# Softmax normalisation of a local attention once per two slots, with four places for the exponents

## The edit

The exponents and row sums get four places, one for each slot of a block; the exponents' tile moves into the unused last quarter of `q_buf`. DVE computes the reciprocals of two groups in one instruction, in odd slots only. POOL scales two groups in one instruction of 512 columns, in even slots only. The counts that ACT, POOL and PE wait for follow.

```diff
--- before.py
+++ after.py
@@ -165,9 +165,9 @@
         v_tokens = sb("v_tokens", [P, 2, INNER])
         v_moved = sb("v_moved", [P, 2, 3, INNER // 2])
         neg_max = sb("neg_max", [P, 2, 4])
-        row_sum = sb("row_sum", [P, 2, 4])
-        inv_sum = sb("inv_sum", [P, 2, 4])
-        exps = sb("exps", [P, 2, 4, KT])
+        row_sum = sb("row_sum", [P, SLOTS, 4])
+        inv_sum = sb("inv_sum", [P, DUO, 2 * 4])
+        exps = q_buf[:, 3 * PAIRS * P:4 * PAIRS * P].rearrange("p (a j k) -> p a j k", a=SLOTS, j=4)
         probs = sb("probs", [P, 4, 4, KT])
         start_place = sb("start_place", [P, 2 * TOKENS])
         attn_T = sb("attn_T", [P, PAIRS, TOKENS])
@@ -556,12 +556,13 @@
             def normed_probs(it, nominal, u, s, K):
 
                 if in_body(nominal, u, s, WEIGH):
-                    G, g = K - WEIGH, (s - WEIGH) % SLOTS
-                    pool.wait_ge(inv_sum_ready, G + 1)
-                    after(pool, pT_ready, (G - 4) // DUO + 1)
-                    pool.tensor_tensor(probs[:, g, :, :], exps[:, g % 2, :, :],
-                                       inv_sum[:, g % 2, :].rearrange("p (j k) -> p j k", k=1)
-                                       .to_broadcast([P, 4, KT]), ALU.mult).then_inc(probs_ready, 1)
+                    pair, g = (K - WEIGH) // DUO, (s - WEIGH) % SLOTS - 1
+                    pool.wait_ge(inv_sum_ready, pair + 1)
+                    after(pool, pT_ready, pair - 1)
+                    pool.tensor_tensor(probs[:, g:g + DUO, :, :].rearrange("p a j k -> p (a j) k"),
+                                       exps[:, g:g + DUO, :, :].rearrange("p a j k -> p (a j) k"),
+                                       inv_sum[:, g // DUO, :].rearrange("p (j k) -> p j k", k=1)
+                                       .to_broadcast([P, 2 * 4, KT]), ALU.mult).then_inc(probs_ready, 1)
 
             def inverse_norms(it, nominal, u, s):
 
@@ -608,7 +609,6 @@
 
             def odd_slot(it, nominal, u, s, K):
 
-                normed_probs(it, nominal, u, s, K)
                 if s == 1:
                     next_low(it, nominal, u)
                 if (u, s) == (2, 1):
@@ -762,11 +762,11 @@
                 if in_body(nominal, u, s, SCORE):
                     G = K - SCORE
                     act.wait_ge(neg_max_ready, G + 1)
-                    after(act, probs_ready, G - 1)
+                    after(act, probs_ready, G // DUO - 1)
                     for j in range(4):
-                        last = act.activation(exps[:, s % 2, j, :], ps[:, scores_bank(s), j * KT:(j + 1) * KT], ACT.Exp,
+                        last = act.activation(exps[:, s, j, :], ps[:, scores_bank(s), j * KT:(j + 1) * KT], ACT.Exp,
                                               bias=neg_max[:, s % 2, j:j + 1],
-                                              accum_out=row_sum[:, s % 2, j:j + 1])
+                                              accum_out=row_sum[:, s, j:j + 1])
                     last.then_inc(exp_ready, 1)
 
             def values_out(it, nominal, u, s):
@@ -1003,7 +1003,8 @@
 
                 if in_body(nominal, u, s, SCORE):
                     dve.wait_ge(exp_ready, K - SCORE + 1)
-                    dve.reciprocal(inv_sum[:, s % 2, :], row_sum[:, s % 2, :]).then_inc(inv_sum_ready, 1)
+                    dve.reciprocal(inv_sum[:, s // DUO, :], row_sum[:, s - 1:s + 1, :].rearrange("p a j -> p (a j)")
+                                   ).then_inc(inv_sum_ready, 1)
 
             def chunk(it, u, s, K):
 
@@ -1120,7 +1121,6 @@
                 if t2 is not None and (u, s) == (1, 0):
                     hidden(t2, 1)
                 cosine_product(it, nominal, u, s, K)
-                inverse_sums(it, nominal, u, s, K)
                 norm_floor(it, nominal, u, s, K)
                 rotary_sum(it, nominal, u, s, K)
                 if t1 is not None and (u, s) == (3, 2):
@@ -1437,7 +1437,7 @@
 
                 if in_body(nominal, u, s, TURN_P):
                     G = K - TURN_P
-                    pe.wait_ge(probs_ready, G + 1)
+                    pe.wait_ge(probs_ready, G // DUO + 1)
                     after(pe, pT_kept, G // DUO)
                     for side in range(DUO):
                         for j in range(2):
```

## The program it belongs to

```python
def attn_layer(x, Wqkv, qs, ksc, Wo):
    q, k, v = jnp.split(x @ Wqkv, 3, -1)         # split into heads
    ...
    q = l2norm(q) * qs
    k = l2norm(k) * ksc
    q = q * cos * scale + rotate_half(q) * sin * scale
    k = k * cos * inv + rotate_half(k) * sin * inv
    out = local_attention(q, k, v)
    return out.transpose(0, 2, 1, 3).reshape(b, n, INNER) @ Wo

def local_attention(q, k, v):
    ...
    sim = jnp.einsum('bhwie,bhwje->bhwij', bq, bk2) * QK_SCALE
    sim = jnp.where(mask, -jnp.finfo(sim.dtype).max, sim)
    attn = jax.nn.softmax(sim, -1)
    out = jnp.einsum('bhwij,bhwje->bhwie', attn, bv2)
```

## Where the time went without the edit

| what | value |
|---|---|
| median of 3 runs | 1761.36 us (1758.24 to 1767.63) |
| the profiled execution | 1760.59 us, its span 1758.8 us |
| PE busy | 1616.6 us (92%) |
| DVE busy | 1459.0 us (83%) |
| ACT busy | 1359.4 us (77%) |
| POOL busy | 1327.1 us (75%) |
| chain that ended last | PE 52%, DVE 14%, issue 13%, ACT 11%, POOL 6% |

### One profiled run, no edit

How to read it: one execution, slowest core, us unless ns; L and a number is a source line. 1 busy time by engine, 2 the same in 40 slices (tenths; PEclk the granted TensorE clock), 3 DMA queues, 4 the chain that set the end, 5 groups by cost and what they waited for, 6 DMA issues and landing times.

```text
span 1758.8 us, 78319 instructions
## 1 busy us (share of the span) xinstructions
PE 1616.6 (92%) x30202; PEld 1140.1 (65%) x30202; DVE 1459.0 (83%) x3464; ACT 1359.4 (77%) x4742; POOL 1327.1 (75%) x1263
## 2 busy tenths in 40 slices
PE   5689999999999999899999999999999999989987
PEld 4566666666666666666666666666666666667664
DVE  8788887887988888878879788888798798888864
ACT  3387877877878878778788688787797887887872
POOL 2499878787788788787887787887878877868750
PEclk9799999999999999999999999999999999999999
DMA  4122222222222222222222222222222222222221
GB/s 117 26 70 56 64 62 53 60 75 63 58 64 60 53 69 68 64 53 59 63 53 73 66 63 52 57 63 72 66 57 63 54 50 68 56 57 56 51 47 34
DMA packets 205153, 106.19 MB, mean 60 GB/s; under 512 B 33910, under 2 KB 202356, under 8 KB 204788
## 3 DMA queue, kind: packets, MB, share of 16 engines
q1 hardware_dynamic: 202676, 100.14, 23.5%
q10 hardware_dynamic: 2112, 1.05, 0.2%
HBM read 18.38 MB, written 1.05 MB: 11 GB/s over the span
## 4 chain that ended last, share of the span: by engine, by line
PE 52%; DVE 14%; issue 13%; ACT 11%; POOL 6%; SPq 4%; DMA 1%; DVEq 0%; ACTq 0%; POOLq 0%
PE ps L1521 15%; PE ps L1533 7%; PE ps L1409 6%; PE ps L1458 6%; PE ps L1378 5%; PE ps L1573 3%; ACT exps L767 3%; POOL inv_norm L571 3%; PE ps L1445 3%; PE ps L1552 2%; DVE sin_part L1023 2%; POOL rotated L580 2%; PE ps L1369 2%; ACT L741 2%; ACT L740 2%
## 5 line engine op out<-in xcount | busy, mean ns | idle before, releaser
L571 POOL TENSOR_TENSOR inv_norm<-norm_floored,minus_half 128x16 f32<-128x16 f32 x192 | 557.1, 2902 | 274.9 <-DVE norm_floored L1041 267.1
L767 ACT ACTIVATE exps<-ps,neg_max 128x64 f32<-128x64 f32 x1536 | 465.5, 323 | 112.2 <-DVE neg_max L1000 105.3
L580 POOL TENSOR_TENSOR rotated<-rotated,inv_norm 128x512 f32<-128x512 f32 x384 | 401.1, 1045 | 0.1
L767 ACT ACTIVATION_READ_ACCUMULATOR exps<-ps,neg_max 128x1 f32 x1536 | 328.0, 214 | 0.0
L1521 PE MATMUL ps<-wqkv_high,shifted_low 128*128 128x512 f32 x576 | 309.2, 537 | 19.1 <-DVE rotated L1061 17.4
L1023 DVE TENSOR_TENSOR sin_part<-ps,rot 128x256 f32<-128x256 f32 x768 | 286.6, 415 | 5.7 <-ACT squares L799 5.0
L562 POOL TENSOR_TENSOR probs<-exps,inv_sum 128x256 f32<-128x256 f32 x384 | 236.0, 615 | 72.6 <-DVE inv_sum L1006 72.6
L1458 PEld LDWEIGHTS ps<-const,rotated 128*128 128x128 f32 x1536 | 191.0, 141 | 137.8 <-issue 90.8
L799 ACT ACTIVATE squares<-ps 128x512 f32<-128x512 f32 x384 | 239.2, 623 | 38.6 <-PE ps L1521 29.9
L1052 DVE TENSOR_TENSOR ps<-ps,rot 128x512 f32<-128x512 f32 x384 | 264.3, 688 | 0.0
L1061 DVE TENSOR_TENSOR rotated<-ps,sin_part 128x512 f32<-128x512 f32 x384 | 260.8, 679 | 0.4 <-issue 0.3
(11 more groups left out here) (180 smaller groups left out, 2753.1 us busy)
## 6 DMA issues: line engine op xcount, KB each, us to landing
v_moved<-v_tokens SPq DMA_DIRECT2D x768, 64.0 KB, 2.1
v_moved<-v_tokens SPq DMA_DIRECT2D x764, 32.0 KB, 1.9
wqkv_raw<-in_L_ffn_Wqkv_dram SPq DMA_DIRECT2D x48, 192.0 KB, 2.6
wo_sb<-in_L_ffn_Wo_dram SPq DMA_DIRECT2D x6, 512.0 KB
shifted<-stream SPq DMA_DIRECT2D x24, 128.0 KB, 2.3
shifted<-stream SPq DMA_DIRECT2D x24, 127.8 KB, 2.4
w_sb<-in_L_ffn_W_dram SPq DMA_DIRECT2D x6, 341.0 KB
x_tok<-in_x_dram ACTq DMA_DIRECT2D x4, 256.0 KB, 5.2
```

Source lines behind the costliest of these rows:

```text
L571: pool.tensor_tensor(inv_norm[:, n, :], norm2_floored[:, n, :], minus_half[:, :], ALU.pow).then_inc(inv_norm_ready, 1)
L580: pool.tensor_tensor(rotated[:, cs, :].rearrange("p (h d) -> p h d", h=8), rotated[:, cs, :].rearrange("p (h d) -> p h d", h=8), inv_norm[ ...
L767: last = act.activation(exps[:, s % 2, j, :], ps[:, scores_bank(s), j * KT:(j + 1) * KT], ACT.Exp, bias=neg_max[:, s % 2, j:j + 1], accum_ ...
```

## Forecast, written ahead of the run

It took the kernel there as bound by several engines in turn, PE carrying 52% of the chain of waits, DVE 14%, ACT 11%, POOL 6%. Terms -5 -3 +1 = -7 us, less noise in the before time, gave 1753 us, range 1740 to 1766.

## On the chip

The kernel now needs 0.86% less time.

The changed kernel takes 1746.4 us (median of 6 runs, 1741.73 to 1750.51), the kernel before 1761.13 us (median of 6 runs, 1758.24 to 1767.63). The ratio is 0.9914, with a 95% interval of 0.989 to 0.9939: 14.7 us faster. In the profiled executions the span falls from 1758.8 to 1745.4 us.

The account below looks back on a forecast made before the run.

Parts of the forecast that it names:

- the sum: Whole kernel: -5 for reciprocals, -3 for exponent waits, +1 for later scaled chunks, together -7 us.
- put down to noise: Time before the change: noise in it was taken off beyond the -7 us, with no size given, placing the forecast at 1753.
- where the long waits for exponents lie: DVE's 83 us of exponent waits in 61 places: the longer ones seemed to be in odd slots, which keep their wait.
- PE's wait for the rotary sum: PE waits for it only 17.4 us in all, claimed to bound what an earlier sum gives back.
- Behind the Gelu: Even slots after the Gelu: 0.32 us wait, 23 turns give 7 us, 3 counted since DVE next waits for ACT or PE.
- The reciprocals: DVE, even slots: 192 dropped at 0.08 us, at most 15 us; 5 us counted, DVE setting the pace in about a third.
- a scaling twice as wide saves POOL time: POOL: about 1.1 us instead of 1.23 us; 192 x 0.15 = 29 us less, off the path.
- the 1 us charged: Even slots' rotated chunk scaled about 0.5 us later; PE's loads wait for POOL only 14.4 us, so 1 us charged.
- The prediction's rival: Later scaled chunk delays PE 0.1 us or more per slot pair, costing 19 us, about 1772 us; slower by over 0.5%: 0.11.

## Afterwards

### Why the time came out at 1746 us, and where the prediction was right and wrong

The prediction was 1753 us within 1740 to 1766; measured were 1746.4 us against 1761.13, ratio 0.9914 (0.989 to 0.9939). The direction and the range held. The reasons did so only in part: the sum gave 7 us, another 1.4 us were put down to noise without a figure that shows it, and 15 us were won, most of them in a place that the sum did not contain. That the time fell within the range was luck, as far as the mechanism goes.

**The main cause.** DVE no longer waits for ACT's exponents in one even slot of each of five turns, in which ACT itself is late. Once in each of layers 2 to 6, in slot (2, 1) of the second turn, the SP queue issues 13 feed-forward loads, some 9 us of issuing, and the shift of the next tokens stands behind them. In the first of these turns ACT, which needs the shifted tokens before the exponents of slot (3, 0), stood idle 4.4 us. In the kernel before, DVE then stood idle 3.8 us in front of the even slot's reciprocal, and with it the rotary sum, the feed-forward input and the next row maximum, for which ACT in turn waited 2.05 us: one stall passed on twice. The change has no reciprocal there, so DVE goes on. The change won 12.2 us in the five such places, of 14.9 us between the profiled executions. With DVE's wait put back in these five slots alone the changed kernel took 1755.6 us against 1758.1 for the kernel before on the same chip (ratio 0.9991, 0.9981 to 1.0001). With nothing but those five reciprocals moved to the end of their slots, the kernel before took 1748.6 us (0.9952, 0.9937 to 0.9967). With the token shift issued ahead of the loads, the kernel took 1742.5 us without the change and 1741.4 with it, on a chip where the kernel before took 1761.9 us.

**The step that failed: where the long waits for exponents lie.** The prediction read DVE's wait for exponents as 83.0 us in 61 places and assumed that the longer ones were in the odd slots, where the wait stays. Most of the 83.0 us was there, 56.4 us in 33 places, but none of these was over 2.1 us. The even slots had 26.6 us in 28 places, and in them the five longest of all, 3.3 to 4.5 us, 19.4 us together; put back alone in the changed kernel, these five waits measured 17.4 us. The total, the count and the longest stood in the view of waits; the turn whose timeline was read was the first of a layer, and held none of the five. The term was counted as 3 us, for the slots behind the Gelu, and was worth some 12 us, elsewhere. The prediction also took PE's wait for the rotary sum, 17.4 us, as the bound on what an earlier sum gives back. That wait hardly changed (17.2 us), so the gain did not come by it; in the five places PE had waited for the feed-forward input, 6.2 us in all, and ACT for the next row maximum, and PE's wait is gone.

**Behind the Gelu** the prediction held that little is won, since DVE waits next for ACT anyway. The traces agree, and even 3 us was high. The 22 waits of 0.32 us there came to 7.1 us, as the prediction had it. Nearly all of them turned into ones of 0.24 us for ACT's squares at the next slot's start, and DVE's waits for squares rose from 5.0 us in 1 place to 14.9 us in 28. With the wait back in all even slots the kernel took 1756.9 us, with it back in the five only 1755.6 us: about 1 us for all the other even slots together, which noise can't be told from (ratios 0.9989 to 1.0012 and 0.9981 to 1.0001).

**The reciprocals** were counted as 5 us, at 0.08 us each where DVE sets the pace, put at a third of the slots without a row that shows it. The 0.08 us was the distance to the next start, but the rotary sum behind waits for the end of the cosine product; it starts 0.72 us after the cosine product's start where it started 0.76 us after. That halves the term. All the saved work on DVE and POOL together was worth 1.2 us, which noise can't be told from (1756.9 us with every wait back against 1758.1 us, ratio 1.0, 0.9989 to 1.0012). A reciprocal that waits for nothing, put back in each even slot of the changed kernel, gave 1748.6 us (0.9953, 0.9935 to 0.997, where the change alone has 0.9914, 0.989 to 0.9939), and the same span in the profiled execution, 1745.4 us; how small its own cost is stays open. The Trainium skill says in "VectorE: DVE Perf Modes", section "Rules for kernel authors", of chained DVE operations: "Minimize op *count*, not sems". What a semaphore costs by itself no run here shows; of this change's gain the lower count was worth about 1 us and the waits on another engine the rest.

**POOL**: the prediction said that a scaling twice as wide saves POOL time, off the path. It took 1.046 us against an estimate of 1.1 us, so 236.0 - 200.8 = 35.2 us less in scalings where 29 us were predicted (by its own 1.23 and 1.1 us it would have been 192 x 0.13 = 25 us). The later scaling of the even slot's chunk raised PE's loads waiting for POOL from 14.4 us in 29 places to 18.6 us in 50, some 4 us instead of the 1 us charged, in waits that need not all lie on the path. The prediction's rival, PE held up by 0.1 us in each of the 192 pairs of slots and 1772 us, did not happen.

The stall is caused neither by DVE nor by POOL, the engines whose work the change cuts, but by the SP queue. The Trainium skill's "DMA: Bandwidth & Descriptors", section "Rules for kernel authors", says of spreading DMAs over issuing engines that "it only saves sequencer issue time". No run here issued the loads from another engine, but the trace shows how much issue time there was: the shift's second half landed 2.9 us after its issue, against a median of 2.4 us, and what made it late was the queue's issue time ahead of it, 9.4 us, of which 4.4 us reached ACT. A single pair of bias loads took 4.59 us of the 9.4, where the pair before it took 0.70; an estimate from these two rows is that with an ordinary third pair the shift would have been issued 3.9 us sooner, and nearly the whole stall would not be there. No run tried that.

What stays open is the size of the smaller terms, and why moving five reciprocals won 9.5 us by the medians and 13.2 us in the five places of the profiled execution. Part of that is the comparison: the profiled execution of the kernel before took 1760.6 us, its median on the chip of that run 1758.1 us.

### What to carry to other kernels

An instruction of 0.17 us can be the costliest of its slot if it stands behind a wait for another engine (3.8 us here) and holds up what follows it: before counting the instructions that a change drops, list the waits that go with them and look at where the longest of them lie, one by one. A total and a longest wait in the view of waits call for a look at that longest place, since a rare stall (five times in 24 turns here) is not in the timeline of an ordinary turn. And when such a stall is found, follow it to its source: issuing the urgent transfer ahead of the 13 loads won 19 us (1761.9 to 1742.5 us), more than the 14.7 us from taking an engine out of its way.

### What the runs showed of the hardware that was not expected

One of the small bias loads held the SP queue far longer than its siblings. The six of a layer load at most 114 x 1 values each; the median one takes 0.33 us of the queue, the longest 3.6 us. In the second turn of layer 2 the first two pairs take 0.69 and 0.70 us and the third 4.59 us (1.10 and 3.44 us in the chain of waits), and so it is in all five layers, 4.16 to 4.59 us. With the loads issued behind the shift it was the third pair again, 4.0 to 4.5 us. Why the third pair is slow was not tried.

The scaling on POOL costs 0.615 us for 256 columns and 1.046 us for 512, so 1.68 ns a column and about 0.18 us beside it: two scalings joined save 0.18 us of POOL's time. Here, where POOL was not the bound, all the work saved on POOL and DVE together was worth 1.2 us of the kernel's, within noise.
